# Value products of three attentions: probabilities as the stationary matrix instead of the values

### What does this kernel compute?

```python
attn = jnp.einsum('bhqd,bhkd->bhqk', q, k) * scale
attn = jax.nn.softmax(attn, axis=-1)
out = jnp.einsum('bhqk,bhkd->bhqd', attn, v)
...
return jnp.einsum('bnc,oc->bno', out, w_proj) + b_proj
```

### What was edited?

The value products exchange their operands: the turned probabilities (98, 128 or 64 tokens wide) are now the stationary matrix, and the 16 value columns with the column of ones, 17 in all, are streamed. The result stands as tokens x channels at once. So ScalarE's copies, TensorE's transposes back, their signals and one iteration of TensorE's loop go, and VectorE's scaling waits on the value products themselves.

```diff
@@ -331,14 +331,17 @@
             (TILES, 2), (NAT, 1), (NAT, 1), (NAT, 1), (NAT, 1))])
 
         a0, a2, a3 = staged(
-            "at_", ("s", "mx", "ex", "tr", "pt", "pv", "oe", "bk", "rd", "at", "otr", "oT", "oV", "proj",
-                    "res"),
-            [(36,) * 6 + (9,) * 4 + (1, 2, 2, TILES, TILES), (12,) * 6 + (3,) * 4 + (1, 1, 1, NAT, NAT),
-             (24,) * 6 + (6,) * 4 + (1, 1, 1, NAT, NAT)])
-
-        groups0 = [(64, WROWS, 0, 2)] * 3 + [(64, WROWS, 2, 2)] * 3 + [(32, 128, 4, 1)] * 3
-        groups2 = [(128, 128, 0, 4)] * 3
-        groups3 = [(64, 128, 0, 2)] * 3 + [(64, 128, 2, 2)] * 3
+            "at_", ("s", "mx", "ex", "tr", "pt", "pv", "rd", "at", "otr", "oT", "oV", "proj", "res"),
+            [(36,) * 6 + (9,) * 2 + (1, 2, 2, TILES, TILES), (12,) * 6 + (3,) * 2 + (1, 1, 1, NAT, NAT),
+             (24,) * 6 + (6,) * 2 + (1, 1, 1, NAT, NAT)])
+
+        groups0 = [(WROWS, 0, 2)] * 3 + [(WROWS, 2, 2)] * 3 + [(128, 4, 1)] * 3
+        groups2 = [(128, 0, 4)] * 3
+        groups3 = [(128, 0, 2)] * 3 + [(128, 2, 2)] * 3
+
+        def outputs(g):
+
+            return ps[:, 5 + g % 3].rearrange("p (j t c) -> p j t c", j=GROUP, c=VW)
         q_mm, q_ev, k_mm = signal("q_mm", 3), signal("q_ev", 3), signal("k_mm", 3)
         sl_mm, sl_hi, sl_ev = signal("sl_mm", SLOT_UNITS), signal("sl_hi", SLOT_UNITS), signal("sl_ev", SLOT_UNITS)
         split_hi, split_lo = signal("split_hi", 6), signal("split_lo", 7)
@@ -730,7 +733,7 @@
 
 
                 units = GROUP * len(groups)
-                for i in range(units + 5):
+                for i in range(units + 4):
                     if i >= units + 2 and spot:
                         warm(3, *spot)
                     if i < units:
@@ -751,16 +754,7 @@
                         if j == 0 and g >= 3:
                             pe.wait_ge(*A["at"].at(it, g - 2))
                         pe.wait_ge(*A["pt"].at(it, u + 1))
-                        w = groups[g][1]
-                        pvs(u, PT[:, u % 3], ps[:, 5 + g % 3, w * j:w * j + w]).then_inc(A["pv"].sem, 1)
-                    if i >= 8 and i % GROUP == 0:
-                        g = i // GROUP - 2
-                        rows, w, _, _ = groups[g]
-                        pe.wait_ge(*A["oe"].at(it, g + 1))
-                        for j in range(GROUP):
-                            last = tp(ps[0:w, 5 + g % 3, rows * j:rows * j + rows], OT[0:rows, g % 2, w * j:w * j + w],
-                                      ident[0:rows, 0:rows])
-                        last.then_inc(A["bk"].sem, 1)
+                        pvs(u, PT[:, u % 3], outputs(g)[:, j, :, 0:HEAD + 1]).then_inc(A["pv"].sem, 1)
 
             loaded(pe, "ident")
             pe.wait_ge(prep_pool, NPOOL)
@@ -886,15 +880,14 @@
 
                 def pvs0(u, pt, o):
                     kind, h = divmod(u, HEADS)
-                    for kt in range(2):
-                        for i in range(2):
+                    for i in range(2):
+                        for kt in range(2):
                             if kind < 2:
-                                last = mm(o[VW * i:VW * i + VW, :], vW[0:WROWS, 2 * kind + kt, h, :],
-                                          pt[0:WROWS, WROWS * (2 * kt + i):WROWS * (2 * kt + i) + WROWS],
-                                          start=kt == 0, stop=kt == 1)
+                                last = mm(o[0:WROWS, i], pt[0:WROWS, WROWS * (2 * kt + i):WROWS * (2 * kt + i) + WROWS],
+                                          vW[0:WROWS, 2 * kind + kt, h, 0:HEAD + 1], start=kt == 0, stop=kt == 1)
                             else:
-                                last = mm(o[0:VW, 64 * kt:64 * kt + 64], vR[:, kt, i, h, :],
-                                          pt[:, 128 * i + 64 * kt:128 * i + 64 * kt + 64], start=i == 0, stop=i == 1)
+                                last = mm(o[64 * i:64 * i + 64, 0], pt[:, 128 * kt + 64 * i:128 * kt + 64 * i + 64],
+                                          vR[:, i, kt, h, 0:HEAD + 1], start=kt == 0, stop=kt == 1)
                     return last
 
                 attention(it, a0, groups0, scores0, ptrans0, pvs0, spot=(0, 392))
@@ -1056,7 +1049,7 @@
 
                 def pvs2(u, pt, o):
                     for t in range(NAT):
-                        last = mm(o[VW * t:VW * t + VW, :], vW[:, t, u, :], pt[:, 128 * t:128 * t + 128],
+                        last = mm(o[:, t], pt[:, 128 * t:128 * t + 128], vW[:, t, u, 0:HEAD + 1],
                                   start=True, stop=True)
                     return last
 
@@ -1112,10 +1105,10 @@
 
                 def pvs3(u, pt, o):
                     g, h = divmod(u, HEADS)
-                    for kt in range(2):
-                        for i in range(2):
-                            last = mm(o[VW * i:VW * i + VW, :], vW[:, 2 * g + kt, h, :],
-                                      pt[:, 256 * i + 128 * kt:256 * i + 128 * kt + 128], start=kt == 0, stop=kt == 1)
+                    for i in range(2):
+                        for kt in range(2):
+                            last = mm(o[:, i], pt[:, 256 * i + 128 * kt:256 * i + 128 * kt + 128],
+                                      vW[:, 2 * g + kt, h, 0:HEAD + 1], start=kt == 0, stop=kt == 1)
                     return last
 
                 attention(it, a3, groups3, scores3, ptrans, pvs3, heads3)
@@ -1227,17 +1220,6 @@
                                                  scale=gb[:, hf, 0:1]).then_inc(out_sig.sem, 1)
 
             def exps(it, A, groups, shape, heads_in=None):
-                def outputs(g):
-
-                    act.wait_ge(*A["pv"].at(it, GROUP * (g + 1)))
-                    if g >= 2:
-                        act.wait_ge(*A["bk"].at(it, g - 1))
-                    rows, w, _, _ = groups[g]
-                    nc.scalar.copy(OT[0:rows, g % 2, 0:GROUP * w], ps[0:rows, 5 + g % 3, 0:GROUP * w]
-                                   ).then_inc(A["oe"].sem, 1)
-
-
-
                 for u in range(GROUP * len(groups)):
                     act.wait_ge(*A["mx"].at(it, u + 1))
                     if u >= 3:
@@ -1249,9 +1231,6 @@
                     last.then_inc(A["ex"].sem, 1)
                     if heads_in and u < HP - 2:
                         heads_in(u + 2)
-                    if u >= 6 and u % GROUP == 2:
-                        outputs(u // GROUP - 1)
-                outputs(len(groups) - 1)
 
             loaded(act, "l0_kbr", "l0_bv", "ident")
             table(ACT.Exp)
@@ -1574,9 +1553,9 @@
                 units = GROUP * len(groups)
 
                 def normalise(g):
-                    rows, w, t0, tiles = groups[g]
-                    dve.wait_ge(*A["bk"].at(it, g + 1))
-                    o = ps[0:w, 5 + g % 3, 0:GROUP * rows].rearrange("p (j t c) -> p j t c", j=GROUP, c=VW)
+                    w, t0, tiles = groups[g]
+                    dve.wait_ge(*A["pv"].at(it, GROUP * (g + 1)))
+                    o = outputs(g)[0:w, :, 0:tiles]
                     den = rden[0:w, g % 2, :, 0:tiles]
                     v.reciprocal(den, o[:, :, :, HEAD]).then_inc(A["rd"].sem, 1)
                     dve.wait_ge(*A["rd"].at(it, g + 1))
```

### Where does the old version spend its time?

One profiled execution on the slowest core, in us unless ns is written; L12 is line 12 of the kernel. 1 busy time (PEld: TensorE's weight loads), 2 busy tenths in 40 slices (PEclk: granted clock), 3 DMA queues, 4 the chain that ended last, 5 costly groups with the idle time before them and its releaser, 6 DMA issues.

```text
span 762.6 us, 12894 instructions
## 1 busy us (share of the span) xinstructions
PE 665.1 (87%) x4751; PEld 517.8 (68%) x4759; DVE 447.8 (59%) x1167; ACT 320.8 (42%) x797; POOL 148.0 (19%) x198
## 2 busy tenths in 40 slices
PE   4979889799887899898988999898789988999991
PEld 4667676667764777767767677776567777667771
DVE  3388868546667688557886204646677856222220
ACT  4566653013743366156676301545336620223330
POOL 5420002105002200122000201300220010456543
PEclk9978999899997999995899999859899998999997
DMA  3294020000000000120003410500000010232331
GB/s 95 87 229 109 2 67 1 20 23 1 1 2 1 1 1 3 47 88 20 2 2 116 103 41 27 131 1 1 1 1 1 1 43 5 43 48 43 47 37 21
DMA packets 19963, 28.81 MB, mean 38 GB/s; under 512 B 4009, under 2 KB 15883, under 8 KB 19774
## 3 DMA queue, kind: packets, MB, share of 16 engines
q1 hardware_dynamic: 14846, 23.03, 10.8%
q0 software_dynamic: 5056, 4.96, 4.4%
HBM read 20.56 MB, written 7.41 MB: 37 GB/s over the span
## 4 chain that ended last, share of the span: by engine, by line
PE 62%; DVE 19%; issue 5%; DMA 5%; ACT 5%; POOL 3%; SPq 0%; POOLq 0%; ACTq 0%; DVEq 0%
PE ps L725 16%; PE ps L1171 5%; PE ps L1030 5%; DMA out<-e_o,scatter_at 4%; PE ps L1006 4%; PE ps L706 3%; PE ps L1117 3%; PE ps L877 3%; PE ps L892 2%; POOL rstd L582 2%; PE ps L1109 2%; PE ps L1053 2%; PE ps L1188 2%; ACT shared_work L1247 2%; PE ps L761 2%
## 5 line engine op out<-in xcount | busy, mean ns | idle before, releaser
L1247 ACT ACTIVATE shared_work<-ps,neg_max 98x196 f32<-98x196 f32 (+3 forms) x360 | 128.7, 416 | 77.1 <-DVE neg_max L1594 75.9
L1594 DVE TENSOR_REDUCE neg_max<-ps 98x2 f32<-98x392 f32 (+3 forms) x168 | 96.0, 573 | 33.8 <-PE ps L1053 14.1
L582 POOL TENSOR_TENSOR rstd<-veps,half_neg 128x1 f32<-128x1 f32 x52 | 28.3, 551 | 430.8 <-DVE veps L1533 430.8
L706 PE MATMUL ps<-ident 112*128 112x112 f32 x728 | 96.8, 283 | 8.4 <-DMA shared_spec<-in_l_sel 7.8
L1606 DVE COPY shared_work<-ps 128x512 f32<-128x512 f32 (+2 forms) x144 | 85.6, 597 | 11.9 <-PE ps L1030 6.8
L706 PEld LDWEIGHTS ps<-ident 112*128 112x128 f32 x728 | 85.7, 156 | 9.6 <-DMA shared_spec<-in_l_sel 7.8
L1171 PE MATMUL ps<-e_w,e_yT 96*128 x184 | 67.0, 486 | 0.5 <-ACT e_yT L1432 0.5
L1030 PE MATMUL ps<-ident,shared_work 128*128 128x128 f32 x288 | 47.0, 288 | 0.0
L667 POOL DMA_INDIRECT out<-e_o,scatter_at x23 | 36.4, 1581 | 45.4 <-DMA out<-e_o,scatter_at 31.1
L1899 DVE COPY heT<-ps 128x384 f32<-128x384 f32 x23 | 12.8, 557 | 50.3 <-PE ps L1180 50.3
L1171 PEld LDWEIGHTS ps<-e_w,e_yT 96*128 96x128 f32 x184 | 32.4, 189 | 13.6 <-issue 1.0
(11 more groups left out here) (287 smaller groups left out, 1303.0 us busy)
## 6 DMA issues: line engine op xcount, KB each, us to landing
e_w<-in_e_gu SPq DMA_DIRECT2D x8, 576.0 KB, 11.0
e_d<-in_e_down SPq DMA_DIRECT2D x1, 2304.0 KB, 9.7
rel_scratch<-shared_rows SPq DMA_DIRECT2D x8, 248.1 KB
w_l_w<-in_l_w SPq DMA_DIRECT2D x2, 576.0 KB, 5.6
shared_k_tok<-in_f_w SPq DMA_DIRECT2D x2, 576.0 KB, 9.1
x_in<-in_x SPq DMA_DIRECT2D x2, 480.0 KB, 6.7
w_l_wqkv<-in_l_wqkv SPq DMA_DIRECT2D x2, 432.0 KB
shared_rows<-rel_scratch SPq DMA_DIRECT2D x12, 64.3 KB
```

The costliest lines, as they stand in the source:

```text
L582: nc.gpsimd.tensor_tensor(rstd[:, t:t + 1], veps[:, t:t + 1], half_neg[:, t:t + 1], ALU.pow).then_inc(L["rstd"].sem, 1)
L706: tp(ps[:, bank, c0:c0 + 112], ident[0:112, :], ident[0:112, 0:112])
L1247: last = nc.scalar.activation(P[r, u % 3, c0:c1], ps[r, u % 3, s0:s0 + c1 - c0], ACT.Exp, bias=neg_max[r, u, n:n + 1], scale=-1.0)
L1594: last = v.tensor_reduce(neg_max[r, i, 0:n], ps[r, i % 3, c0:c0 + n * w].rearrange("p (n w) -> p n w", w=w), AX.X, ALU.min)
```

### What were the times without the change?

| what | value |
|---|---|
| time, median of 3 runs | 763.98 us (763.41 to 766.46) |
| the profiled execution | 764.36 us |
| its span | 762.6 us |
| PE busy, instructions | 665.1 us (87%), 4751 |
| PEld busy | 517.8 us (68%) |
| DVE busy | 447.8 us (59%) |
| ACT busy | 320.8 us (42%) |
| chain that ended last, by engine | PE 62%, DVE 19%, issue 5%, DMA 5%, ACT 5%, POOL 3% |

### What was expected?

TensorE was taken to bound the three attentions, with VectorE nearly full: about 51 us added for products, less 14 for transposes, 6 at the ends and 8 for gaps, makes 23 us slower, 787 us, range 775 to 800 us.

### What happened to the run time?

Run time went up by 22.0%.

The changed kernel takes 933.15 us (median of 4 runs, 925.83 to 938.56) against 763.86 us: a ratio of 1.2201 with a 95% interval of 1.2108 to 1.2295. The profiled execution took 930.68 us, with a span of 928.8 us and a mean granted TensorE clock of 0.744, where the kernel before had 0.932.

A forecast was written before the change was run, and what follows sets the result against it.

The forecast's parts named there:

- The gating product: Existing product with 128 stationary columns, 8 streamed; sixteen records take 1.92 us, paced by loading weights, taken as the price.
- products, first attention, windows: Value products in the first attention's windows: 0.65 us more for each of 24 pairs, at an estimated 1.5 us against 0.87.
- products, first attention, rest: The 12 pairs of value products in the first attention's rest, with 64 stationary columns, taken as even.
- products, second attention: Value products of the second attention: 1.28 us more for each of 12 pairs, at 1.92 us against 0.64.
- products, third attention: Value products of the third attention: 0.85 us more for each of 24 pairs, at 1.92 us against 1.07.
- back transposes: 36 groups of TensorE's transposes back in the attentions, removed at about 0.4 us each: 14 us less.
- VectorE's wait at the six ends: Wait for ScalarE's copy and the transposes behind it at each attention's end, removed: some 6 us beyond the transposes' 14.
- shorter ends and gaps of TensorE: Some 6 us off at the six attentions' ends, and 8 us for gaps where TensorE now waits for VectorE or ScalarE.
- The strongest way to the other side: VectorE sets the attentions' pace, TensorE's longer products fit in its waits: about 755 us; chance of over 0.5% faster 0.08.

### Why was the prediction wrong?

**The direction was right, the size was not.** Forecast were 787 us with a range of 775 to 800 us; measured were 933.15 us, 169 us more than before instead of 23.

**The step that failed: every term of the sum was priced at full clock.** The price of the new products came from a product in the gating with 128 stationary columns and 8 streamed ones, sixteen records in 1.92 us. That price was good as long as the clock held: the first batch in the third attention (the sixteen records of two units) took 1.86 us. But the sum assumed that the clock would hold, and nothing in it asked what the change would do to the clock; this term stood at nothing without a reason. In the third attention of the first pass the granted clock then fell to half, from the 2.4 to the 1.2 GHz level, within the second batch, and in the first attention, which begins at the low level in the kernel before too, it no longer rose. The batch went to 3.43 us, and everything else that TensorE does in the attentions slowed with it: the transposes of the probabilities, untouched by the change, went from 47.0 to 72.5 us, and the third attention's scores from 24.0 to 34.2 us. The gating product showed the price of a few records, not what hundreds of them do to the engine.

**The main cause of the 169 us is the halved clock, and behind these wide loads it was the few streamed columns that cost it.** With the same wide loads but up to 128 streamed columns per product instead of 17, the clock in the six attentions was 0.95 to 1.00 instead of 0.50 to 0.64, and the kernel took 781.63 us: 151.5 us of the loss went away by adding work. With 17 columns in the third attention alone, that attention fell to 0.56 and 0.58 and grew from 49.3 us in both passes to 78.2 and 80.1 us. One stretch of low clock is no doing of the products and no part of the loss: the changed kernel's second attention of the first pass ran some 14 us at 0.50 before its first product, and so did the kernel before in its second pass. In all these kernels the few columns stood behind wide loads; whether 17 streamed columns behind narrow loads would also have cost the clock was not tried.

**The records show no idle time that would explain it.** TensorE was busy 77.61 of 77.70 us in the third attention at a clock of 0.58. Busy here means covered by records: at full clock a record with 17 columns lasts 0.18 us and the next starts some 0.11 us later, so they cover the stage without a gap, and how much of it the array itself worked can't be read from them. The Trainium skill, page "TensorE: Matmul & The Clock Gate", Part 1, describes a clock gate with a half-rate and a full-rate state and names idle time as what brings the half rate back. The trace agrees on the two levels (0.50 and 1.00), but here the low one came with an engine that the records show busy throughout, and the measurement decides: records without gaps did not keep the clock in this kernel. The Trainium skill, page "Trainium Kernel Development and Optimization", section Performance Expectations, warns that matmul busy time is a bad metric for the distance to the roofline; the trace agrees, since PE's busy share rose from 87% to 92% while the kernel slowed by 22%.

**What was right, once the clock is restored.** The kernel with 128 streamed columns shows the exchange of operands at full clock: 781.63 us, 16.7 us above the 764.89 us of the kernel before in the same series (ratio 1.0235, interval 1.016 to 1.031), where the prediction had 23. In the profiled executions the attentions were 19.1 us longer, and 6.6 us more are hidden by chance: there the kernel before spent the first 14 us of one second attention at 0.50 and took 33.6 us for it, against 27.0 us in the other pass. With that taken out the attentions are 25.7 us longer. The forecast of 23 was near either figure, in part because its errors cancel: the products cost 9 us more than forecast, and the transposes and waits gave back 6 us more. Its terms, in busy time of TensorE, the last row in waiting time of VectorE:

| term | forecast | before | 128 columns streamed |
|---|---|---|---|
| products, first attention, windows (98-wide loads) | 15.6 us more | 22.2 us | 46.0 us |
| products, first attention, rest (64-wide loads) | even | 13.0 us | 13.5 us |
| products, second attention | 15.4 us more | 8.3 us | 23.2 us |
| products, third attention | 20.4 us more | 26.0 us | 46.6 us |
| back transposes | 14 us less | 17.2 us | none |
| VectorE's wait at the six ends | about 6 us less | 8.1 us | 3.1 us |

The second and third attentions came out as forecast (14.9 and 20.6 us more). The windows of the first cost 23.8 us more instead of 15.6 (which had 0.65 us a batch for 1.5 less 0.87, 0.63 us). There 128 columns are streamed past 98 stationary ones, and the price with 17 columns at full clock was never seen; an estimate from the changed kernel's half-clock batches, 2.73 us with 98 stationary columns and 3.43 us with 128, and its full-clock batch of 1.86 us is 1.48 us, near the 1.5 us of the forecast. The back transposes were 17.2 us and not 14. In all the products cost 59.9 us more, the transposes 17.2 us less, and the attentions only 19.1 us more. So 23.6 us vanished: 6.6 us are the low clock in the kernel before, and some 17 us went in shorter ends and gaps of TensorE, for which the forecast had taken off 14 us.

**The strongest way to the other side** (VectorE sets the pace, TensorE's longer products fit in its waits) failed. In the third attention of the first pass VectorE's row minimum waited 4.2 us for TensorE's scores before, 12.0 us with 128 streamed columns and 30.0 us in the changed kernel; TensorE set the pace in both new forms. The waits in that order (total, times, longest):

```profile
DVE neg_max L1594 <- PE ps L1109: 4.2, 9, 0.6
...
DVE neg_max L1584 <- PE ps L1112: 12.0, 13, 1.3
...
DVE neg_max L1573 <- PE ps L1102: 30.0, 13, 3.3
```

### What carries over to other kernels?

Price an exchange of stationary and moving operands twice: by the wider loads at the clock of today, and by the low clock in case the new mix costs it, as 17 columns behind each wide load did here. A short burst of the new kind at full clock elsewhere in the trace prices a record and not the stage. If the granted clock falls in a stage where TensorE is busy throughout, stream more columns behind the same loads, as a test and perhaps as a remedy: here 17 and 128 columns behind a load of 128 cost about the same at full clock (1.86 us for a batch of sixteen records, and 46.6 us over 24 batches, 1.94 us each).

### What did the runs show of the hardware that was not expected?

- A kernel got 16% faster (933.15 to 781.63 us) by streaming several times as many product columns, most of whose results are overwritten.
- In the third attention of the first pass the clock fell from 1.00 to 0.50 within the second batch of products, after 2 us of transposes and scores at full clock between the two, and with TensorE's records covering all of the 10 us before it.
- With few columns streamed the spacing of the new records goes by the load. At full clock sixteen records with 128 stationary columns took 1.92 us with 8 streamed columns and 1.86 us with 17. (1.86 us less the 0.18 us of one record) over 15 makes 0.112 us; at half clock (3.43 less 0.375) over 15 makes 0.204 us, and with 98 stationary columns (2.73 less 0.328) over 15 makes 0.160 us. The Trainium skill, page "TensorE: Matmul & The Clock Gate", section LDWEIGHTS, gives a load's time as its columns divided by 1.2, which makes an estimate of 107 ns for 128 columns; the trace's 112 ns at full clock agrees, its 204 ns at half clock doesn't, and the measurement decides.
- The same width of 64 streamed columns left the clock at 1.00 in the second and third attentions and at 0.55 in the first, which began at 0.50. In the first the loads are also narrower (98 columns). What separates them was not tried.
